# Vision tower with two feed-forwards: the tanh-form GELU as one ScalarE activation

### What does this kernel compute?

```python
def _L0_tok_ref(input, patch_w, ..., ff1_w, ff1_b, ff2_w, ff2_b):
    ...
    def ff(y):
        return jax.nn.gelu(y @ ff1_w + ff1_b) @ ff2_w + ff2_b   # approximate (tanh) form
    identity = x
    x = ff(x)
    x = sparse_attn(x)          # softmax: Exp
    x = x + identity
    identity = x
    x = ff(x)
    x = x + identity
    return x
h = _L0_tok_ref(...)            # 16 tiles of 128 tokens, F = 768
h = concatenate([cls_tok, h])
h = h + _L0_attn_ref(_layernorm(h), ...)   # top-k attention: Exp
h = h + _L0_ffn_ref(_layernorm(h), ...)    # router: sigmoid; experts: silu
```

### What was edited?

The two feed-forward helpers of ScalarE and VectorE give way to one activation for each half, from PSUM into the hidden tile. Empty pieces (`yield`) stand where pieces were taken away, so that the words of ORDER keep their meaning. Without the factor 0.5 left to apply, the two additions behind the second matmul become plain additions. The tile `sq` and the semaphores of the steps between are gone.

```diff
@@ ScalarE
             def ff(s, v, n):
-                for step, half in (("sq", 0), ("sq", 1), ("th", 0), ("th", 1)):
-                    cols, u = slice(384 * half, 384 * half + 384), big[s][:, half, 0:384]
-                    yield f"{step}{n}{'ab'[half]}"
-                    if step == "sq":
-                        act.wait_ge(S(f"ff{n}_up"), 2 * v - 1 + half)
-                        f(sq[s][:, cols], u, ACT.Square, scale=0.044715 ** 0.5).then_inc(S(f"ff{n}_sq"), 1)
-                    else:
-                        act.wait_ge(S(f"ff{n}_poly"), 2 * v - 1 + half)
-                        f(hid[s][:, cols], sq[s][:, cols], ACT.Tanh, scale=0.7978845608028654).then_inc(S(f"ff{n}_th"), 1)
+                for half in range(2):
+                    cols = slice(384 * half, 384 * half + 384)
+                    yield f"gelu{n}{'ab'[half]}"
+                    act.wait_ge(S(f"ff{n}_up"), 2 * v - 1 + half)
+                    f(hid[s][:, cols], big[s][:, half, 0:384], ACT.Gelu_apprx_tanh).then_inc(S(f"ff{n}_hid"), 1)
+                    yield
@@ VectorE
-            def ff(s, v, n):
-                for step, half in (("poly", 0), ("poly", 1), ("hid", 0), ("hid", 1)):
-                    cols, u = slice(384 * half, 384 * half + 384), big[s][:, half, 0:384]
-                    yield f"{step}{n}{'ab'[half]}"
-                    if step == "poly":
-                        dve.wait_ge(S(f"ff{n}_sq"), 2 * v - 1 + half)
-                        stt(sq[s][:, cols], sq[s][:, cols], 1.0, u, ALU.add, ALU.mult).then_inc(S(f"ff{n}_poly"), 1)
-                    else:
-                        dve.wait_ge(S(f"ff{n}_th"), 2 * v - 1 + half)
-                        stt(hid[s][:, cols], hid[s][:, cols], 1.0, u, ALU.add, ALU.mult).then_inc(S(f"ff{n}_hid"), 1)
@@ VectorE, tokens
-                yield from ff(0, v, 0)
+                for _ in range(4):
+                    yield
...
-                stt(norm[:], small[0][:, 0:D], 0.5, ff2_b[:], ALU.mult, ALU.add).then_inc(S("y_ready"), 1)
+                tt(norm[:], small[0][:, 0:D], ff2_b[:], ALU.add).then_inc(S("y_ready"), 1)
@@ VectorE, second_ff
-                yield from ff(1, v, 1)
+                for _ in range(4):
+                    yield
...
-                stt(h2[v % 2][:], small[1][:, 0:D], 0.5, h1_bias[:], ALU.mult, ALU.add).then_inc(S("h2_ready"), 1)
+                tt(h2[v % 2][:], small[1][:, 0:D], h1_bias[:], ALU.add).then_inc(S("h2_ready"), 1)
```

More of the change, by code:

```diff
@@ L326 @@
     slots_done count_mm active_ready rank_mm pick_ready list_mm hot_ready index_mm gathered0
-    xe_T xeT_ready einner0 eup0 einner1 gathered1 y_done ff0_sq ff0_poly
-    ff0_th at0_sub ff1_sq ff1_poly ff1_th at1_s_sb at1_sub
+    xe_T xeT_ready einner0 eup0 einner1 gathered1 y_done
+     at0_sub    at1_s_sb at1_sub
     at1_exp sh_th eth0 eth1 step pe_ready sums top_max c_h3_ready
@@ L439, in tower_kernel @@
         xmT = two("xmT", [128, 256])
-        sq0, hid0 = sb("sq", [128, F]), sb("hid", [128, F])
+        hid0 = sb("hid", [128, F])
         q_blk = of(range(2), "q_blk", [128, 2, 2, 128])
@@ L459, in tower_kernel @@
         k_blk0, at = carve(at, 128, NH, NP)
-        sq1, at = carve(at, 128, F)
         hid1, at = carve(at, 128, F)
@@ L464, in tower_kernel @@
         assert at <= 5760
-        sq, hid = (sq0, sq1[0]), (hid0, hid1[0])
+        hid = (hid0, hid1[0])
         v_pair = {0: (v_pair0[:], v_pair0[:]), 1: (v_pair1[:], odd_v[0].rearrange("p (g h) d -> p g h d", g=2))}
```

### Where does the old version spend its time?

How to read it: one execution, slowest core, us unless ns; L and a number is a source line. 1 busy time by engine, 2 the same in 40 slices (tenths; PEclk the granted TensorE clock), 3 DMA queues, 4 the chain that set the end, 5 groups by cost and what they waited for, 6 DMA issues and landing times.

```text
span 934.0 us, 22043 instructions
## 1 busy us (share of the span) xinstructions
PE 829.8 (89%) x7539; PEld 734.0 (79%) x7539; DVE 708.0 (76%) x3681; ACT 344.4 (37%) x971; POOL 282.1 (30%) x354
## 2 busy tenths in 40 slices
PE   3687899899899899899899999998998999999993
PEld 2576688788788888888899989988877777777762
DVE  4446899999899899899998987777665556565562
ACT  0335553544545544544545444422211122222221
POOL 7111212412412303313213131121120355554553
PEclk7889999999999999999999999999987899998997
DMA  8500010101101101101101100010111566565651
GB/s 237 134 18 1 2 40 9 39 19 36 29 17 36 30 17 37 30 11 42 30 11 39 31 19 11 26 36 20 41 36 48 133 172 158 145 146 134 152 123 27
DMA packets 50277, 54.23 MB, mean 58 GB/s; under 512 B 9013, under 2 KB 43579, under 8 KB 50156
## 3 DMA queue, kind: packets, MB, share of 16 engines
q1 hardware_dynamic: 41228, 43.89, 16.5%
q0 software_dynamic: 6352, 7.62, 4.7%
q10 hardware_dynamic: 2608, 1.60, 0.7%
HBM read 42.40 MB, written 10.69 MB: 57 GB/s over the span
## 4 chain that ended last, share of the span: by engine, by line
PE 44%; DVE 39%; issue 5%; ACT 5%; SPq 3%; DVEq 1%; DMA 1%; POOL 1%; POOLq 0%; ACTq 0%
DVE b_arena L1589 10%; PE p_big L1041 5%; PE p_big L1046 4%; SPq L621 3%; DVE b_top_a L1575 3%; PE p_big L732 3%; PE p_big L696 3%; PE p_big L697 3%; DVE b_top_d L1575 2%; PE p_shared L866 2%; PE p_small L703 2%; PE p_shared L867 2%; DVE b_top_b L1575 2%; DVE b_top_c L1575 2%; PE p_shared L872 2%
## 5 line engine op out<-in xcount | busy, mean ns | idle before, releaser
L696 PE MATMUL p_big<-b_xT,b_ff1a 128*128 128x128 f32 x384 | 76.8, 283 | 1.2 <-ACT b_xT L1071 1.2
L697 PE MATMUL p_big<-b_xT,b_ff1b 128*128 128x128 f32 x384 | 75.8, 280 | 0.0
L1864 POOL DMA_INDIRECT b_arena<-x_rows,b_index x44 | 43.5, 988 | 102.0 <-DVE b_index L1657 95.3
L1041 PE MATMUL p_big<-b_xeT,b_arena 128*116 128x192 f32 x320 | 64.5, 346 | 0.6 <-ACT b_xeT L1179 0.6
L1071 ACT COPY b_xT<-p_small 128x256 f32<-128x256 f32 x96 | 35.1, 380 | 79.0 <-PE p_small L687 78.8
L1798 POOL TENSOR_TENSOR b_arena<-b_kY,b_mask_k 64x256 f32<-64x256 f32 x16 | 9.8, 610 | 178.1 <-ACT b_kY L1096 178.1
L732 PE MATMUL p_big<-b_arena,b_q_blk 128*128 128x256 f32 (+3 forms) x256 | 49.3, 335 | 15.8 <-ACT b_q_blk L1103 15.8
L696 PEld LDWEIGHTS p_big<-b_xT,b_ff1a 128*128 128x128 f32 x384 | 61.0, 198 | 2.5 <-ACT b_xT L1071 2.5
L1829 POOL TENSOR_TENSOR b_arena<-b_arena 128x768 f32<-128x768 f32 x16 | 27.0, 1687 | 116.3 <-DVE b_arena L1601 116.3
L1041 PEld LDWEIGHTS p_big<-b_xeT,b_arena 128*116 128x116 f32 x320 | 52.1, 185 | 11.5 <-issue 10.8
L697 PEld LDWEIGHTS p_big<-b_xT,b_ff1b 128*128 128x128 f32 x384 | 60.0, 197 | 0.0
(11 more groups left out here) (393 smaller groups left out, 2538.0 us busy)
## 6 DMA issues: line engine op xcount, KB each, us to landing
b_arena<-in_w_gate_up SPq DMA_DIRECT2D x20, 464.0 KB
b_arena<-in_w_down SPq DMA_DIRECT2D x20, 336.0 KB
b_xp<-in_xp SPq DMA_DIRECT2D x16, 384.0 KB, 3.1
b_arena<-in_w_gate_up SPq DMA_DIRECT2D x40, 116.0 KB
xT_rows<-b_xmT SPq DMA_DIRECT2D x16, 128.0 KB, 1.9
b_xT_late<-xT_rows SPq DMA_DIRECT2D x16, 128.0 KB, 2.5
h_rows<-b_h SPq DMA_DIRECT2D x16, 96.0 KB, 1.6
x_rows<-b_xm SPq DMA_DIRECT2D x32, 48.0 KB, 2.0
```

Source lines behind the costliest of these rows:

```text
L696: mm(o, ff1a[:, c * 128:(c + 1) * 128], xTa[s][:], start=True, stop=False)
L697: last = mm(o, ff1b[:, c * 128:(c + 1) * 128], xTb[s][:], start=False, stop=True)
L1041: mm(big[r][0:SC, bank, j * CAP:(j + 1) * CAP], w_gu[s][:, c:c + SC], xeT[s][:, 0, :], start=(j == 0), stop=False)
L1864: G.indirect_dma_start(xg[s][0:rows, h, :], None, x_rows[:, :], bass.IndirectOffsetOnAxis(index[s][0:rows, h:h + 1], 0)).then_inc(S(f"gath ...
```

### What were the times without the change?

| what | value |
|---|---|
| time, median of 3 runs (lowest to highest) | 918.19 us (918.11 to 918.74) |
| profiled execution: its span (its own device time isn't listed apart) | 934.0 us |
| TensorE matmul busy | 829.8 us, 89% |
| VectorE busy | 708.0 us, 76% |
| ScalarE busy | 344.4 us, 37% |
| 100 to 500 us: TensorE / VectorE / ScalarE busy | 367.2 / 376.1 / 197.8 us |
| chain that ended last, whole span | TensorE 44%, VectorE 39%, ScalarE 5% |
| mean granted TensorE clock | 0.960 |

### What was expected?

With VectorE and TensorE both near full, TensorE's idle time was taken to bound the gain; 24 us of table loads less 16 us saved made 8 us slower, 926 us, 8 times in 10 between 898 and 946.

### Faster or slower?

Change in run time: -0.51%.

The changed kernel took 913.96 us (median of 8 runs, 911.73 to 915.27) against 918.25 us before, timed beside it, a ratio of 0.9949 with a 95% interval of 0.9932 to 0.9965: 0.5% faster, where 926 us and a loss were forecast. The profiled execution took 914.89 us, with a span of 913.1 us.

A forecast was written before the change was run, and what follows sets the result against it.

The forecast's parts named there:

- TensorE as the limit of the gain: Between 100 and 500 us, with VectorE 94% and TensorE 92% busy, work taken from VectorE pays only while TensorE idles for it.
- 16 us of direct gain: TensorE's waits for VectorE's norm and attention outputs, 11 us between 100 and 500 us, go: 1 us a tile, 16 tiles.
- Two switches of table a tile: ScalarE switches to the GELU and back each tile, two loads of 1283 ns; GELU's table held separate at three to one.
- 24 us lost to them: Of 2.6 us of ScalarE table loads a tile, 1.5 us reach TensorE, over 16 tiles; the rest falls into idle time.
- The forecast's own rival, 900 us: GELU, Tanh and Exp share a table, or loads hide in ScalarE's waits; TensorE's waits shrink; about 900 us; faster 0.41.

### Why was the prediction wrong?

The forecast was 8 us slower: 16 us saved where TensorE waits for VectorE, 24 us lost to ScalarE's table loads. The kernel came out 4.3 us faster (913.96 against 918.25 us, ratio 0.9949, interval 0.9932 to 0.9965). Both terms have the right sign and were far too large, the loss above all: where the clock allows a comparison, 5.6 us were saved and 1.7 us lost.

The comparison needs a stretch at one clock. The 16 tiles are marked by the bias addition behind the first feed-forward. From the first to the last of these 16 additions the traces of before took 529.7, 529.7 and 530.2 us and those of the changed kernel 529.5 and 533.7 us, as if nothing had been gained. But in the first four steps from one addition to the next the granted clock of TensorE was lower in the traces of the changed kernel (a mean of 0.92 and 0.91 of its two levels, 1.2 and 2.4 GHz, against 0.96, 0.94 and 0.94), and these steps took 125.5 and 129.7 us against 121.3 to 121.8. From the fifth addition to the router's pick for the class tokens the clock is 1.00 in all traces, and that stretch took 531.2 or 531.3 us before and 527.3 or 527.4 us after. That the whole sums agree is a coincidence: the slower first steps cancel what the later ones gain.

- **TensorE as the limit of the gain: right.** VectorE's 48.2 us of GELU work between 100 and 500 us went away and came back as 40.9 us of waiting for TensorE at the next bias addition. From the fifth to the fourteenth addition TensorE was busy for 299.9 us of 325.8 before and for 298.9 us of 320.3 after. VectorE's 94% busy and its 39% of the chain of waits did not make it the engine to relieve: TensorE was as full beside it.
- **16 us of direct gain: right in kind, mis-sized.** The step was to count TensorE's waits for VectorE's norm and attention outputs (11.0 us between 100 and 500 us, 1 us a tile) as time that the saving would remove. They are 9.9 us afterwards. VectorE's order is fixed, and it put the bias addition, which needs TensorE, right behind the emptied pieces, so little that TensorE waits for came earlier. From the fifth to the fourteenth addition the saving was 5.5 us in nine steps, 0.6 us a tile, and most of it came from other waits: 1.5 us at ScalarE's copies into q_blk, 1.1 at VectorE's norm, 1.8 at short waits for VectorE's half of the GELU and its router input. With seven later pieces of VectorE's work drawn ahead of the addition in 11 tiles, the wait there fell to 4.7 us, these nine steps took 317.6 in place of 320.3 us, and the kernel 910.53 us.
- **Two switches of table a tile: right in kind.** There are 34 loads more, of 1283 ns.
- **24 us lost to them: mis-sized, it was 1.7 us where it can be read.** The step was to let 1.5 us of a tile's 2.6 us of loads reach TensorE, with the one load before, which started after its wait, as the pattern. The 17 loads ahead of the GELUs started right behind the preceding work (ScalarE was idle for 1.5 us ahead of all of them), in ScalarE's wait for TensorE; in one tile 0.77 us of that wait was left over. TensorE's wait for the copies into q_blk, where the forecast let the loads show, fell from 13.4 to 11.9 us. The loads ahead of the router's Exp delayed VectorE by 2.8 us in 400, which had time to spare; only towards the end of the tiles, at 530.28 us, one started behind its wait, and TensorE then waited 1.2 us for VectorE in that step, against 0.3 us without the loads. With Tanh in the GELU's place (other hidden values, the same matmuls, and no extra loads) the stretch from the fifth addition to the pick took 525.7 us against 527.4. The loads cost more once VectorE's order is altered: with and without them, 524.6 and 519.8 us.
- **The forecast's own rival, 900 us: half right.** It foresaw that the loads hide in ScalarE's waits, which most did, and that TensorE's waits then go, which they did only in part: its idle time in the nine steps fell from 26.0 to 21.4 us.

The main cause of the small outcome is this: TensorE's own work fills the steps, so the change could save only 5.6 us there, most of it in TensorE's waits, and the loads gave back 1.7 us. The 3.9 us that remain at full clock stand in every trace and are close to the 4.3 and 4.1 us between the medians of the two series. The two kernels with the altered order agree with this: 6.7 us less than before at full clock with the loads and 11.5 without, against 7.0 and 11.3 us between the medians.

What stays open is the rest of the time, the first four steps and the stretch behind the pick, which follows the granted clock. From the router's pick to the first expert Tanh the traces took 43.0, 37.6 and 43.0 us before and 38.6 and 36.8 us after, in code that the change does not touch. That this rest is the same on average in both kernels is not shown. The kernel without the loads is the exception: 5.6 us shorter than before at full clock, it took 917.33 us, no different from before, with a lower mean granted clock over its runs (0.964 against 0.972); no run isolated why.

### What carries over to other kernels?

When two engines are both above 90% busy, the share of the chain that one of them holds is no price: VectorE's busy time between 100 and 500 us fell from 376.1 to 332.7 us, the chain moved to TensorE, and nine steps of the tiles went from 325.8 to 320.3 us. Under a fixed order of instructions, look at what stands next behind the removed ones: if it needs the other engine, most of the saving turns into a wait there; altering the order brought 2.7 us more here, and 5.9 us where there were no loads (in the kernel before it was not tried). A table switch is priced by what ScalarE would be waiting for at that moment, not by 1283 ns each: 25 of them, behind the fifth bias addition, cost 1.7 us in one order and 4.8 us in another. And a difference of half a per cent is to be looked for where the granted clock is the same: the sum over all steps hid it here.

### What did the runs show of the hardware?

A table load could start ahead of the wait of its activation: the load at 404.69 us ended 0.77 us before TensorE released the GELU. It could also start behind a wait: the one at 530.28 us came after 0.98 us of waiting for the router's logits. The GELU's table also serves Tanh and Copy, so only Exp and the GELU switch it. The same code between the stages took from 36.8 to 43.1 us, at a mean granted clock of 0.91 to 0.76, enough to hide or imitate a change of half a per cent in a single trace, while stretches at a clock of 1.00 repeated to 0.1 us. And one execution of the kernel before took 178.3 us for an expert loop that took 161.2 us in the other seven traces.
